# Tokens of the first sequence first, weights in eight pieces each

**Profiler page.** The page is one execution under the profiler, slowest core; times in us unless marked ns, Lnnn a source line. Parts: engine busy times, 40 slices in busy tenths (PEclk is TensorE's granted clock), DMA queues, the critical chain, the costliest instruction groups (busy, mean ns, idle before and its releaser), DMA issues.

```text
span 1430.4 us, 19171 instructions; the slowest of 8 cores (1421.7 to 1430.4 us)
## 1 busy us (share of the span) xinstructions
PE 1212.1 (85%) x5904; PEld 551.9 (39%) x5904; DVE 1008.2 (70%) x1579; ACT 696.1 (49%) x1012; POOL 118.8 (8%) x299
## 2 busy tenths in 40 slices
PE   0008998787999998887999998897999999797998
PEld 0003443333444444343444444342444444243443
DVE  0016588989565768989666768989667667989653
ACT  0118564352665565353655565262555666353441
POOL 1001110100011100000111100010110001010100
PEclk9999999999999999998999999898999999899999
DMA  9990000000123000000023000000032000000011
GB/s 158 184 189 1 1 1 1 1 1 1 45 78 114 1 1 1 0 1 1 17 102 118 1 1 1 1 1 1 1 118 106 14 1 1 0 1 1 1 60 59
DMA packets 10754, 49.58 MB, mean 35 GB/s; under 512 B 1440, under 2 KB 1568, under 8 KB 9760
## 3 DMA queue, kind: packets, MB, share of 16 engines
q1 hardware_dynamic: 9648, 33.68, 6.7%
q0 software_dynamic: 1008, 14.68, 6.2%
HBM read 46.26 MB, written 16.78 MB: 44 GB/s over the span
## 4 chain that ended last, share of the span: by engine, by line
PE 59%; DVE 19%; issue 9%; ACT 4%; DMA 4%; another core or an unknown queue 3%; POOL 1%; DVEq 1%; SPq 0%; ACTq 0%; POOLq 0%
PE G L273 19%; PE G L275 19%; PE G L260 18%; DVE S L449 5%; DMA R<-x 3%; DVE E L455 3%; DVE E L425 3%; PE Tp L244 3%; ACT ztm L497 2%; DVE D L441 2%; ACT X L527 1%; ACT E L551 1%; DVE small L353 1%; DVE small L454 1%
## 5 line engine op out<-in xcount | busy, mean ns | idle before, releaser
L365 DVE SCALAR_TENSOR_TENSOR X<-zfm,small,X 128x512 bf16<-128x512 bf16 x448 | 323.4, 744 | 29.7 <-ACT X L527 29.3
L527 ACT ACTIVATE X<-zfm,sml_s 128x512 bf16<-128x512 bf16 x448 | 293.1, 711 | 0.2 <-issue 0.2
L260 PE MATMUL G<-X,fwkt_s 128*128 128x512 bf16 x1024 | 235.3, 382 | 29.5 <-DVE X L365 29.0
L497 ACT ACTIVATE ztm<-R,small 128x1024 bf16<-128x1024 f32 x96 | 118.8, 1237 | 234.1 <-POOL small L620 234.1
L273 PE MATMUL G<-fwrt_s,X 128*128 128x512 bf16 x512 | 194.0, 379 | 0.1
L273 PE MATMUL G<-fwvt_s,E 128*128 128x512 bf16 x512 | 194.0, 379 | 0.0
L275 PE MATMUL G<-fwvt_s,E 128*128 128x512 bf16 x512 | 194.0, 379 | 0.0
L275 PE MATMUL G<-fwrt_s,X 128*128 128x512 bf16 x512 | 194.0, 379 | 0.0
L260 PE MATMUL G<-X,wrt_s 128*128 128x512 bf16 x512 | 131.7, 404 | 46.4 <-DVE E L418 46.4
L260 PEld LDWEIGHTS G<-X,fwkt_s 128*128 128x128 bf16 x1024 | 98.5, 98 | 143.5 <-issue 35.1
L382 DVE SCALAR_TENSOR_TENSOR E<-E,G 128x1024 f32<-128x1024 f32 x64 | 78.1, 1220 | 103.1 <-PE G L275 103.0
(11 more groups left out here) (55 smaller groups left out, 1272.4 us busy)
## 6 DMA issues: line engine op xcount, KB each, us to landing
R<-x SPq DMA_DIRECT2D x32, 512.0 KB, 3.7
out<-R SPq DMA_DIRECT2D x32, 512.0 KB, 2.7
fwkt_s<-fwkt POOLq DMA_DIRECT2D x1, 2048.0 KB, 17.5
fwrt_s<-fwrt POOLq DMA_DIRECT2D x1, 2048.0 KB, 31.1
fwvt_s<-fwvt POOLq DMA_DIRECT2D x1, 2048.0 KB, 44.7
wkt_s<-wkt POOLq DMA_DIRECT2D x1, 2048.0 KB, 58.4
wvt_s<-wvt POOLq DMA_DIRECT2D x1, 2048.0 KB, 72.1
wrt_s<-wrt POOLq DMA_DIRECT2D x1, 2048.0 KB, 85.7
```

The source lines that it names most:

```text
L260: last = t_.matmul(bank(f), w3[name][:, cc, 128 * j:128 * (j + 1)], x[:, cc, :], start=cc == 0, stop=cc == 7)
L365: v.scalar_tensor_tensor(x, z3[seq_of(p)][:, cc, 0:BLK], omu_ap(p, m, cc), x, ALU.mult, ALU.add).then_inc(vX, 1)
L497: s_.activation(ztm[n % 2][:], rtile(p, t), AF.Identity, bias=rn[n % 4][:, 1:2], scale=rn[n % 4][:, 0:1]).then_inc(aN, 1)
L527: s_.activation(xslot(p, m)[:, cc, :], z3[seq_of(p)][:, cc, 1:BLK + 1], AF.Identity, scale=mu_ap(p, m, cc)).then_inc(aM, 1)
```

**Timings so far.**

| | before |
|---|---|
| median time | 1432.16 us |
| time of the profiled execution | 1431.89 us |
| span of its slowest core (core 3) | 1430.4 us |
| TensorE busy | 1212.1 us, 85% |
| VectorE busy | 1008.2 us, 70% |
| ScalarE busy | 696.1 us, 49% |
| GpSimd busy | 118.8 us, 8% |
| chain that ended last, by engine | TensorE 59%, VectorE 19%, issue 9%, ScalarE 4%, DMA 4%, unknown queue 3% |
| TensorE busy between 20 and 100 us | 4.0 us, all of it transposes |
| DMA engines' busy share between 20 and 100 us | 0.98 to 1.01 |

**Computes.**

```
x = x + 0.5 * ffn(layernorm(x))      # x: 16 sequences x 2048 tokens x 1024
x = x + attn(layernorm(x))
x = x + 0.5 * ffn(layernorm(x))      # the same weights as the first ffn

ffn(x):   xk, xr = mixes of x with the token before it (mu_k, mu_r)
          sigmoid(xr @ W_r.T) * (relu(xk @ W_k.T)**2 @ W_v.T)
attn(x):  k, v, r = three such mixes @ Wk.T, Wv.T, Wr.T   (r: sigmoid)
          num, den = decayed running sums over time of exp(k)*v and exp(k)
          (r * num / den) @ Wo.T
```

**Patch.**

- The token tiles of the first block are the first loads of SyncE; the constants go to ScalarE's queue. GpSimd issues the first weight pieces only when the second token tile has landed.
- Each weight comes in eight transfers of 128x1024 with a semaphore each. GpSimd issues them between its statistics: two pieces of the feed-forward key weight (fwkt) before tile 0, two before tile 2, the other four and the two other feed-forward weights before tile 4 (the first tile of the second sequence), the four attention weights before tile 8.
- The tokens of the second sequence are issued when the sixth piece of fwkt has landed.
- TensorE waits for a piece just before the first matmuls that read it, in phases 0 and 2 only. The weights of the chunked matmuls are laid out by output chunk, so that chunk j reads piece j alone.
- In phase 0, the second sequence's statistics move behind the squares of key chunks 4 to 7, its normalisation behind the last key eviction, and its four transposes behind the first receptance tile.

```diff
@@ -154,7 +154,7 @@
         return X[(mix_no(p) + m) % 3][:].rearrange("p (cc t) -> p cc t", cc=8)
 
 
-    sW = {n: sem("w_" + n) for n in WNAMES}
+    sW = {n: [sem(f"w_{n}{k}") for k in range(8)] for n in WNAMES}
     sC = sem("consts")
     sLoad = [[sem(f"load{s}{t}") for t in range(4)] for s in range(2)]
     sStore = [[sem(f"store{s}{t}") for t in range(4)] for s in range(2)]
@@ -245,28 +245,32 @@
                                     z[:, cc * 128:(cc + 1) * 128], idb[:])
             last.then_inc(sT, 1)
 
-        def weight_ready(p, name):
-            if p < 4:
-                t_.wait_ge(sW[name], 16)
+        def weight_ready(p, name, k):
+
+            if p in (0, 2):
+                t_.wait_ge(sW[name][k], 16)
 
         def chunk(p, m, name, j, f):
 
             x = xslot(p, m)
             bank_free(f)
+            weight_ready(p, name, j)
             last = None
             for cc in range(8):
                 if j == 0:
                     t_.wait_ge(vX, 8 * (mix_no(p) + m) + cc + 1)
-                last = t_.matmul(bank(f), w3[name][:, cc, 128 * j:128 * (j + 1)],
+                last = t_.matmul(bank(f), w3[name][:, j, 128 * cc:128 * (cc + 1)],
                                  x[:, cc, :], start=cc == 0, stop=cc == 7)
             return last
 
-        def token_tile(f, lhs, name, ready=None):
+        def token_tile(p, t, f, lhs, name, ready=None):
 
             bank_free(f)
             bank_free(f + 1)
             last = None
             for cc in range(8):
+                if t == 0:
+                    weight_ready(p, name, cc)
                 if ready is not None:
                     t_.wait_ge(ready[0], ready[1] + cc + 1)
                 a = lhs(cc)
@@ -278,34 +282,31 @@
 
         def k_stage(p, name):
             f0 = fill_no(p)
-            weight_ready(p, name)
             for j in range(8):
                 chunk(p, 0, name, j, f0 + j).then_inc(sK, 1)
-                if j % 2 == 1 and p + 1 < NPH:
+                if j % 2 == 1 and 0 < p < NPH - 1:
                     transposes(p + 1, j // 2)
 
         def ffn(p):
             f0, fi = fill_no(p) + 8, ffn_no(p)
             k_stage(p, "fwkt")
-            weight_ready(p, "fwrt")
-            weight_ready(p, "fwvt")
             t_.wait_ge(vX, 8 * (mix_no(p) + 2))
             x = xslot(p, 1)
             for t in range(4):
                 c = slice(128 * t, 128 * (t + 1))
-                token_tile(f0 + 4 * t, lambda cc: x[:, cc, c],
+                token_tile(p, t, f0 + 4 * t, lambda cc: x[:, cc, c],
                            "fwrt").then_inc(sR, 1)
                 if t == 0:
+                    if p == 0:
+                        for u in range(4):
+                            transposes(1, u)
                     t_.wait_ge(vKa, 8 * fi + 8)
-                token_tile(f0 + 4 * t + 2, lambda cc: ka(cc)[:, c],
+                token_tile(p, t, f0 + 4 * t + 2, lambda cc: ka(cc)[:, c],
                            "fwvt").then_inc(sV, 1)
 
         def attn(p):
             f0, ai = fill_no(p) + 8, attn_no(p)
             k_stage(p, "wkt")
-            weight_ready(p, "wvt")
-            weight_ready(p, "wrt")
-            weight_ready(p, "wot")
             for j in range(8):
                 chunk(p, 1, "wvt", j, f0 + 2 * j).then_inc(sAv, 1)
                 if j == 0:
@@ -317,7 +318,8 @@
                 chunk(p, 2, "wrt", j, f0 + 2 * j + 1).then_inc(sAr, 1)
             for t in range(4):
                 c = slice(128 * t, 128 * (t + 1))
-                token_tile(f0 + 16 + 2 * t, lambda cc: gj(cc)[:, c], "wot",
+                token_tile(p, t, f0 + 16 + 2 * t, lambda cc: gj(cc)[:, c],
+                           "wot",
                            (vG, 8 * ai) if t == 0 else None).then_inc(sO, 1)
 
         t_.wait_ge(sC, 16 * 3)
@@ -372,6 +374,8 @@
             for j in range(8):
                 v.wait_ge(aK, 8 * p + j + 1)
                 v.tensor_mul(ka(j), ka(j), ka(j)).then_inc(vKa, 1)
+                if p == 0 and j >= 4:
+                    stats(1, j - 4)
                 if j == 4 and from_load(q) and q > 1 and q < NPH:
                     stats(q, 3)
             for cc in range(8):
@@ -465,9 +469,8 @@
                 mix(q, 1, 2 * t + 1)
                 stats(nx, t)
 
-        for p in range(2):
-            for t in range(4):
-                stats(p, t)
+        for t in range(4):
+            stats(0, t)
         for m in range(2):
             for cc in range(8):
                 mix(0, m, cc)
@@ -479,6 +482,9 @@
 
 
     def scalar_program(s_):
+        s_.dma_start(sml[:], sml_d).then_inc(sC, 16)
+        s_.dma_start(idb[:], idf_d).then_inc(sC, 16)
+        s_.dma_start(two[:], two_d).then_inc(sC, 16)
         s_.wait_ge(sC, 16 * 3)
         s_.activation(dec[:, 0:1], sml[:, 40:41], AF.Exp)
         s_.activation(dec[:, 2:3], sml[:, 41:42], AF.Exp)
@@ -549,7 +555,17 @@
             for j in range(8):
                 s_.wait_ge(sK, 8 * p + j + 1)
                 s_.activation(ka(j), bank(f0 + j), AF.Relu).then_inc(aK, 1)
-                after_k(p, j)
+                if p > 0:
+                    after_k(p, j)
+            if p == 0:
+                norm(1, 0)
+                norm(1, 1)
+                evict_z(1, 0)
+                norm(1, 2)
+                evict_z(1, 1)
+                norm(1, 3)
+                evict_z(1, 2)
+                evict_z(1, 3)
             for cc in range(8):
                 mu_z(q, 0, cc)
             for t in range(4):
@@ -590,8 +606,6 @@
         for t in range(4):
             norm(0, t)
             evict_z(0, t)
-        norm(1, 0)
-        norm(1, 1)
         for m in range(2):
             for cc in range(8):
                 mu_z(0, m, cc)
@@ -603,10 +617,21 @@
 
 
     def gpsimd_program(g):
-        for nm in WNAMES:
-            g.dma_start(w_sb[nm][:], w_d[nm]).then_inc(sW[nm], 16)
-        g.wait_ge(sC, 16 * 3)
+        def weight(nm, first, behind):
+            for k in range(first, behind):
+                c = slice(C * k, C * (k + 1))
+                g.dma_start(w_sb[nm][:, c], w_d[nm][:, c]).then_inc(sW[nm][k], 16)
+
+
+        between = {0: [("fwkt", 0, 2)], 2: [("fwkt", 2, 4)],
+                   4: [("fwkt", 4, 8), ("fwrt", 0, 8), ("fwvt", 0, 8)],
+                   8: [(nm, 0, 8) for nm in WNAMES[3:]]}
+        g.wait_ge(sLoad[0][1], 16)
         for n in range(4 * NPH):
+            for piece in between.get(n, []):
+                weight(*piece)
+            if n == 0:
+                g.wait_ge(sC, 16 * 3)
             r, m = rn[n % 4], mv[n % 4]
             g.wait_ge(vS, n + 1)
             if n >= 4:
@@ -626,10 +651,9 @@
             o = SEQ * seq_of(p) + BLK * block_of(p) + 128 * t
             return slice(o, o + 128)
 
-        y.dma_start(sml[:], sml_d).then_inc(sC, 16)
-        y.dma_start(idb[:], idf_d).then_inc(sC, 16)
-        y.dma_start(two[:], two_d).then_inc(sC, 16)
         for p in range(2):
+            if p == 1:
+                y.wait_ge(sW["fwkt"][5], 16)
             for t in range(4):
                 y.dma_start(rtile(p, t),
                             x_d[rows(p, t), :]).then_inc(sLoad[p][t], 16)
@@ -688,10 +712,15 @@
         a = np.asarray(w, dtype=f32).T.reshape(8, 128, C)
         return np.ascontiguousarray(a.transpose(1, 0, 2).reshape(128, 8 * C))
 
+    def cols_by_chunk(w):
+
+        a = np.asarray(w, dtype=f32).T.reshape(8, 128, 8, 128)
+        return np.ascontiguousarray(a.transpose(1, 2, 0, 3).reshape(128, 8 * C))
+
     def by_head(w):
 
         a = np.asarray(w, dtype=f32).reshape(128, 8, C).transpose(1, 0, 2)
-        return rows_by_chunk(a.reshape(C, C))
+        return cols_by_chunk(a.reshape(C, C))
 
     def rows_by_head(w):
 
@@ -699,7 +728,7 @@
             np.asarray(w, dtype=f32).T.reshape(128, 8 * C))
 
     weights = {
-        "fwkt": rows_by_chunk(L0_ffn_W_k), "fwrt": rows_by_chunk(L0_ffn_W_r),
+        "fwkt": cols_by_chunk(L0_ffn_W_k), "fwrt": rows_by_chunk(L0_ffn_W_r),
         "fwvt": rows_by_chunk(L0_ffn_W_v), "wkt": by_head(L0_attn_Wk),
         "wvt": by_head(L0_attn_Wv), "wrt": by_head(L0_attn_Wr),
         "wot": rows_by_head(L0_attn_Wo),
```

**Predicted.** Loads, not an engine, bound the start. The first value tile's end moves from 139.1 to about 63.5 us, a 75.6 us difference, less some 5 us for gaps and delays: 1361 us, range 1349 to 1381 us.

**Outcome.** Change in run time: -5.4%.

The changed kernel takes 1356.31 us (median of four runs, 1352.15 to 1358.91) against 1433.88 us for the kernel before in the same comparison. The ratio is 0.9461, with a 95% interval of 0.9422 to 0.95: faster by 77.6 us. (Of the runs of before, those in which the cores of a die were clocked down are left out of the ratio.)

What follows compares the result with a forecast made beforehand.

Steps and rivals of the forecast that it cites:

- The start is bound by loads, not by an engine: Ahead of the first matmul stage, loads set the time: first weight matmul at 110.95 us, weights and tokens sharing transfer engines.
- The first value tile ends near 63.5 us rather than 139.1 us: First feed-forward stage: needs both token sets and three weights, last piece at 62.2 us, value tile ending about 63.5 us.
- 75.6 us: Start of the kernel: forecast difference between the first value tile's end before, 139.1 us, and after, about 63.5 us.
- The attention weights land near 115 us: Loads behind the first stage: attention weights need some 46 to 55 us more, landing before the third stage near 128 us.
- About 5 us to be taken off for gaps: Deduction from the gain: some 5 us for queue gaps, smaller pieces, GpSimd issuing 20 pieces first, and stretched first evictions.
- the landing prices in the sum: Loading at the start: three weights at 13.6 us carrying about three tiles, five tiles at 3.7 us, start at 2.9 us.
- The first matmul may start near 22 us: First matmul stage: first matmuls may start near 22 us, but only fill the wait for pieces.
- The strongest way to no gain: Weight loading: pieces an eighth as long make each weight cost 38 us, not 13.6 us; time 1435 us or more.
- order as the reason: Start: all seven weights issued at once share engines with tokens; moving 8 MB of 14.7 MB later frees the first stage.

**Why the prediction was right, and where it missed.**

It forecast 1361 us (1349 to 1381); the kernel took 1356.31 us. Point by point:

- *The start is bound by loads, not by an engine.* Right. With the order of the loads and the length of their rows changed, TensorE's busy time hardly moved (1212.1 to 1209.8 us), and the span's slowest core ends 77.7 us sooner.
- *The first value tile ends near 63.5 us rather than 139.1 us, because both token sets and three weights must land.* Right, and for the reason given: in the changed kernel the chain of waits runs through the last piece of the value weight, landed at 64.95 us, and the second key stage (the key matmuls of the second phase) starts at 86.39 us rather than 159.82 us. That is 73.4 us; the forecast had 75.6 us. These are the slowest cores of the two traces, core 3 before and core 1 after; on core 1 in both it is 75.3 us.
- *The attention weights land near 115 us, before the third stage needs them near 128 us.* Right: the last pieces were issued until 70.5 us and landed up to 44.8 us later, and that stage starts at 130.1 us in the chain and waits for no weight.
- *About 5 us to be taken off for gaps.* Mis-sized. Gaps of 4.2 us in the DMA engines were there, but the landing prices in the sum had been generous, so the start lost only 2.2 us of the 75.6 us. And behind the start the forecast had nothing, while the time fell by some 2 to 4 us more. Core by core, the second key stage came 73 to 77 us sooner. The first store of the first block came another 2.3 to 5.2 us sooner on the five cores whose granted clock in the last 40 us ahead of it was 1.00 (the upper of the two levels throughout), where it had been 0.93 to 0.96 before; on the other three, at 0.93 to 0.96 in both kernels, it came sooner by the same amount as the key stage, within 0.6 us. One of these three is core 1, the slowest core of the profiled execution. So the clock goes with this remainder core by core, but what raised it is not shown; and the interval of the whole gain, 72 to 83 us, is wider than the remainder.
- *The first matmul may start near 22 us.* Wrong: 31.0 us. The constants, now on a queue of their own but issued beside the token tiles, landed at 11.3 us and held the first statistics, and the four tiles then went through transposition 3.5 us apart. It cost nothing directly: the key stage was done by 49 us, and the first value tile still waited 0.96 us for the last piece of its weight. Indirectly it delayed GpSimd's issues, and so made the gap. The wait of 0.96 us also says that it was a near thing: the transposes of the second sequence, which stand ahead of the value tile, would have set its end had the weight landed 1 us sooner.
- *The strongest way to no gain: short pieces make a weight cost 38 us.* It did not happen. Once only weights were under way, between 70 and 110 us, the engines moved 163 GB/s with eight column pieces for each weight in the order of before, and 164 GB/s with whole weights in the order of the change.

**The main cause.** In the kernel before, the first weight matmul started only at 110.95 us, because the last token tile landed at 104.8 us: the tokens shared the transfer engines with all seven weights. The forecast named order as the reason: all weights were issued at once, so the tokens had to share with weights that nobody needed yet. That step was incomplete. It did not ask in what shares. The queue of the tokens and the queue of the weights take turns packet by packet: in the kernel before, from 25 to 100 us, 761 packets of weights went beside 764 of tokens; with each weight in two column pieces 900 beside 903 (25 to 75 us), in eight 853 beside 857 (10 to 30 us). A packet of data is one row, and a weight row was 16 KB against a token row of 4 KB in SBUF, so one token tile came through for each whole weight, one in 14.3 us, and the eighth tile landed with the seventh weight at 104 us. With the order of before untouched and only the weights cut into eight column pieces, a tile came each 3.3 us and the kernel took 1371.7 us, 62 us less; with two column pieces a tile each 8.1 us and 1404.4 us (one run); with eight pieces cut by partitions, rows as long as before, a tile each 12.7 us and 1433 to 1438 us, nothing. In that last run the packets again went one for one (859 beside 852), but the engines also moved only 135 GB/s rather than 186, so its tie is not due to the row length alone. The Trainium skill says the same in kind (DMA: Bandwidth & Descriptors, section "Queues, rings and completion order"): each engine goes round the queues that have work, "at *packet* granularity". This case's traces agree: the profile counts 1008, 2016 and 8064 packets in the weights' queue for one, two and eight column pieces, and the tiles come 14.3, 8.1 and 3.3 us apart. The page gives 9 to 17 descriptors (orders for one stretch of bytes each) as typical of a packet; what goes one for one in these traces is smaller, a single row or one of the 16 short packets that each transfer has besides.

The order is the second cause, and it too is enough alone for most of the gain. With the order of the change and whole weights, the kernel took 1360.5 us, 73 us less than before: what the tokens compete with is then three weights and no longer seven. The two parts do not add up, 62 and 73 us alone and 77.6 us together, because both remove the same wait, that of the first stage for tokens behind attention weights; what remains with both is the landing of the 10.5 MB that the stage needs (eight tiles and three weights). What each part has beyond the other shows at the second key stage: it starts at 99.8 us with pieces alone (GpSimd issues 56 transfers before the first statistics, until 31.3 us), at 93.9 us with the order alone (the second sequence's tokens again stand between whole weights until 57 us), and at 86.4 us with both.

**What to carry to other kernels.**

Where two queues load at once, look at the row length on each before the order. Here the queues went one packet for one packet, so the one with the short rows (4 KB against 16 KB) got the small share of the bytes, and its transfers took the time of the other's. Cut the rows of what is needed late to the length of the rows that are needed first, or issue it later; either alone brought most of the gain here, and a forecast that adds up the two counts it twice. Cut along the columns: the same number of pieces cut by partitions left the rows long, and loaded more slowly as well. Then price the start by the bytes that the first stage needs, not by when the first matmul can begin.

**What the runs showed of the hardware.**

Many small transfers cost the engines nothing here when they were cut along the columns: with such 256 KB pieces queued one behind the other the weights moved at 163 GB/s in SBUF bytes, with whole 2 MB weights at 164 GB/s (326 to 328 GB/s read, worked out from float32 in and bf16 out). Cut by partitions, 16 rows to a piece, 256 KB pieces moved at 122 GB/s, a quarter less. The Trainium skill (DMA: Bandwidth & Descriptors, section "Bandwidth") asks to batch transfers to 1 MiB or more; with dozens of them in flight the column pieces show no loss below that, and the pieces of 16 partitions show one, so size alone does not decide it here. What the pieces cost besides is GpSimd's time, 0.53 us each (4.22 us for eight), and its other work stands behind them: with 56 of them ahead of the first statistics, VectorE had its part of these ready at 14.5 us, and GpSimd turned to them at 31.7 us.
